# Last block of the second layer: one head after the other instead of both heads together

**Profile.** One profiled execution on the slowest core, in us unless ns is written; L12 is line 12 of the kernel. 1 busy time (PEld: TensorE's weight loads), 2 busy tenths in 40 slices (PEclk: granted clock), 3 DMA queues, 4 the chain that ended last, 5 costly groups with the idle time before them and its releaser, 6 DMA issues.

```text
span 3092.3 us, 96415 instructions
## 1 busy us (share of the span) xinstructions
PE 2927.6 (95%) x40717; PEld 2517.0 (81%) x40717; DVE 2730.3 (88%) x2726; ACT 1507.2 (49%) x2278; POOL 512.6 (17%) x460
## 2 busy tenths in 40 slices
PE   3999999999999999999959999999999999999994
PEld 3766777666677666677659999999999999999994
DVE  5899889999988999988979999989899998989992
ACT  6777777777777777777743020302112030210204
POOL 7033222333312333312210000000000000000000
PEclk7999999999999999999979999999999999999997
DMA  8867778877777878677222222323222223322220
GB/s 133 105 93 97 96 100 103 100 107 103 101 95 98 103 106 105 100 95 99 59 77 48 62 55 62 69 56 69 52 72 55 55 69 62 69 48 56 54 49 7
DMA packets 601363, 243.10 MB, mean 79 GB/s; under 512 B 545296, under 2 KB 562192, under 8 KB 601120
## 3 DMA queue, kind: packets, MB, share of 16 engines
q0 software_dynamic: 41376, 92.41, 25.8%
q1 hardware_dynamic: 538496, 138.71, 22.3%
q10 hardware_dynamic: 21248, 8.40, 1.4%
HBM read 293.87 MB, written 79.83 MB: 121 GB/s over the span
## 4 chain that ended last, share of the span: by engine, by line
PE 75%; DVE 15%; issue 3%; ACT 3%; POOL 2%; DMA 1%; SPq 0%; DVEq 0%; ACTq 0%; POOLq 0%
PE acc L1108 46%; PE acc L1093 14%; PE acc L1079 13%; DVE ep_sb L839 7%; DVE ep_sb L849 6%; ACT ep_sb L642 1%; PE aux L1169 1%; PE aux L1148 1%; DMA m_sb<-mask_scratch 1%; DVE oc L859 1%; PE aux L1158 1%; DVE es L798 0%; DMA mask_scratch<-in_adj_dram 0%; POOL v L441 0%; POOL rstd L431 0%
## 5 line engine op out<-in xcount | busy, mean ns | idle before, releaser
L1108 PE MATMUL acc<-v,ep_sb 128*128 (+1 forms) x24576 | 1417.0, 220 | 14.2 <-issue 14.2
L1108 PEld LDWEIGHTS acc<-v,ep_sb 128*128 128x128 f16 x24576 | 1414.6, 98 | 14.9 <-issue 14.6
L963 DVE SCALAR_TENSOR_TENSOR ep_sb<-v_raw,xT_hi,m_sb 128x1024 f32<-128x1024 f32 x1024 | 1257.7, 1281 | 101.4 <-PE acc L1108 97.0
L1093 PEld LDWEIGHTS acc<-v_raw,ep_sb 128*128 128x128 f16 x12288 | 737.6, 98 | 192.9 <-issue 61.9
L1093 PE MATMUL acc<-v_raw,ep_sb 128*128 128x129 f16 (+1 forms) x12288 | 794.1, 220 | 39.3 <-DVE ep_sb L839 39.1
L849 DVE TENSOR_TENSOR ep_sb<-ep_sb,m_sb 128x1024 f32<-128x1024 f32 x512 | 672.2, 1313 | 128.7 <-ACT ep_sb L642 126.0
L642 ACT ACTIVATE ep_sb<-acc,beta_n,beta_s 128x1024 f32<-128x1024 f32 x512 | 617.4, 1206 | 251.8 <-PE acc L1079 222.8
L839 DVE TENSOR_TENSOR ep_sb<-ep_sb 128x1024 f16<-128x1024 f32 x512 | 661.8, 1293 | 0.0
L650 ACT CAST ep_sb<-ep_sb 128x1024 f16<-128x1024 f32 x512 | 530.7, 1036 | 72.9 <-DVE ep_sb L849 67.9
L1079 PE MATMUL acc<-xT_hi,xT_lo 128*128 128x512 f16 x1024 | 388.4, 379 | 0.0
L1079 PE MATMUL acc<-xT_lo,xT_hi 128*128 128x512 f16 x1024 | 388.3, 379 | 0.0
(11 more groups left out here) (134 smaller groups left out, 1210.0 us busy)
## 6 DMA issues: line engine op xcount, KB each, us to landing
mask_scratch<-in_adj_dram POOLq DMA_DIRECT2D x64, 1024.0 KB, 15.5
v_raw<-weight_scratch POOLq DMA_DIRECT2D x8, 1024.0 KB, 7.2
v<-in_x_dram SPq DMA_DIRECT2D x8, 512.0 KB, 6.4
m_sb<-mask_scratch SPq DMA_TRANSPOSE x256, 4.2
xb<-in_x_dram ACTq DMA_DIRECT2D x16, 256.0 KB, 7.4
x_scratch<-xb POOLq DMA_DIRECT2D x16, 256.0 KB, 2.7
h_scratch<-hb POOLq DMA_DIRECT2D x16, 256.0 KB, 3.9
xT_hi<-h_scratch POOLq DMA_DIRECT2D x8, 512.0 KB, 5.2
```

The source lines that it names most:

```text
L963: ins = dve.scalar_tensor_tensor(out=p1[:, u, k, :], in0=w_pair[b % 2][:, k, :], scalar=c_pair[:, k, ds(jt, 1)], in1=mask_at(q, u), op0=AL ...
L1093: ins = pe.matmul(acc0(t), tile_columns(p_16[:, r, wh, s * BLK:(s + 1) * BLK], t), v0[:, ds((q * UNR + u) * (2 * VP) + vh * VP, VW)], star ...
L1108: ins = pe.matmul(acc1(i), p1_half[:, u, k, t * P:(t + 1) * P, 1 - wh], v1_16[:, ds(jt * 2 * HW + (2 * k + vh) * VP, VW)], start=(first an ...
```

**Starting point.**

- time, median of 3 (lowest, highest): 3093.86 us (3093.01, 3093.89)
- the profiled execution: its time, its span: 3094.16 us, 3092.3 us
- TensorE, VectorE, ScalarE, GpSimd busy, share of the span: 95%, 88%, 49%, 17%
- 2800 to 2860: PE, DVE, ACT busy of 60.0 us: 60.0, 55.1, 4.1
- last value matmul ends: 3037.3 us
- epilogue of the last block, along the chain, us: copies 0.66, reciprocal 0.26, scaling 4.79, residual 2.30, sums 4.79, squares 6.27, power 2.92, normalising 6.27
- then two rounds, us: transposes 1.98 and 1.95, evictions 1.21 each; output matmuls 3.80 and 3.54, relu 1.03, exp 1.06, elu 1.23; two adds of 0.7 end the second
- last store issued, end of the span: 3088.9 us, 3092.3 us
- granted TensorE clock: 2980 to 3020, 3040 to 3060, 3060 to 3092: 1.00, 0.57, 0.61

**Task.**

```python
def _L1_gnn_ref(x, adj, ff0_w, ff1_w, attn_w, g1, b1, g2, b2):
    x_norm = _ln(x, g1, b1)
    mask = (adj > 0) | jnp.eye(n, dtype=bool)
    h_next = 0
    for i in range(K):
        h = x_norm @ ff0_w[i].T
        e = leaky_relu((h @ attn_w[i, :c])[:, None] + (h @ attn_w[i, c:])[None, :])
        atten = softmax(where(mask, e, NEG), axis=1)
        att = atten @ h + x
        att = _ln(att, g2, b2)
        h_next = h_next + elu(att @ ff1_w[i].T) / K
    return h_next
h = jnp.maximum(_layernorm(x, axis=-1), 0.0)
x = x + _L1_gnn_ref(h, adj, ...)
```

**Patch.** The last block goes over all 64 key tiles for head 0, then over all 64 for head 1, so its masks are loaded twice: 32 turns, each with half the products and matmuls of a turn before. They are written out one by one, without loops. The epilogue of block 7 is spread over these turns as before, and behind it head 0's own epilogue; head 1's runs after the last turn. For both heads the mean and variance come from bn_stats and bn_aggr on VectorE, division and residual are one instruction per row tile on VectorE, and of head 1 half of the row tiles are normalised on VectorE. Head 0's elu and the residual are put into the output tile (`ob_all`) early, and head 1 adds its part. `stats`, which is called here, was there before:

```diff
@@ -230,6 +238,9 @@
             return acc[:, 4 + t // 2, (t % 2) * VW:(t % 2 + 1) * VW]
 
         w_T_psum = aux[0:KN // 2, 0, 0:2 * P].rearrange("p (s n) -> p s n", s=2)
+
+        LB = NB1 - 1
+        HEAD_BANKS = [[(0, 3), (3, 6), (6, 8)], [(8, 9), (9, 12), (12, 15), (15, 16)]]
 
         def acc1(i):
             return acc[:, i // 3, (i % 3) * VW:(i % 3 + 1) * VW]
...
@@ -381,11 +401,16 @@
                     sp.wait_ge(p_made, S1 // 2 + (q - MBUF + 1) * UNR1)
                 load_mask1(0, q)
             sp.wait_ge(own_last, 16)
-            with sp.Fori(1, NB1) as b:
+            with sp.Fori(1, LB) as b:
                 with sp.Fori(0, NQ1) as q:
                     sp.wait_ge(mask_in, (NB * NQ + b * NQ1 + q) * 16)
                     sp.wait_ge(p_made, S1 // 2 + (b * NQ1 + q - MBUF + 1) * UNR1)
                     load_mask1(b, q)
+            for k in range(K):
+                with sp.Fori(0, NQ1) as q:
+                    sp.wait_ge(mask_in, (NB * NQ + (LB + k) * NQ1 + q) * 16)
+                    sp.wait_ge(p_made, S1 // 2 + ((LB + k) * NQ1 + q - MBUF + 1) * UNR1)
+                    load_mask1(LB, q)
 
 
         @block.gpsimd
@@ -555,7 +580,7 @@
             pool.wait_ge(pv_done, S1)
             load_h1(0)
             load_x1(0)
-            for n in range(1, NB1 + 1):
+            for n in range(1, NB1):
                 if n + 1 < NB1:
                     pool.wait_ge(p_made, S1 // 2 + n * NT)
                     load_weights(n + 1)
@@ -567,8 +592,16 @@
                 if n < NB1:
                     pool.wait_ge(ob_done, 2 * n)
                     load_x1(n)
+            for k in range(K):
+                pool.wait_ge(hs2_done, (k + 1) * TPB1)
+                link(pool.tensor_scalar(hvar[:], hs2[:, :, 1], LN_EPS, None, ALU.add), hvar_done, k + 1)
+                pool.tensor_tensor(hrstd[:], hvar[:], neg_half1[:, 0:TPB1], ALU.pow).then_inc(hrstd_done, 1)
+                pool.wait_ge(hrstd_done, k + 1)
+                link(pool.tensor_tensor(hmean[:], hs2[:, :, 0], hrstd[:], ALU.mult), hmean_done, k + 1)
+                pool.tensor_scalar(hshift[:], hmean[:], -1.0, None, ALU.mult).then_inc(hshift_done, 1)
             for i in range(2):
-                pool.wait_ge(out_stored[i], NB1 * 16)
+                pool.wait_ge(out_stored[i], LB * 16)
+            pool.wait_ge(last_stored, 32)
 
 
         @block.scalar
@@ -776,11 +809,37 @@
             act.wait_ge(factors_done, 3 * K)
             for c in range(NCH):
                 scale_values(c)
-            for n in range(1, NB1 + 1):
+            for n in range(1, NB1):
                 sums1(n)
                 att_sums(n)
                 att_norm(n)
                 elu_exp(n)
+
+            flat_aux = aux[:, :, :].rearrange("p b n -> p (b n)")
+            for k in range(K):
+                for j, (lo, hi) in enumerate(HEAD_BANKS[k]):
+                    if j < len(HEAD_BANKS[k]) - 1:
+                        act.wait_ge(head_bank, 2 * k + j + 1)
+                    else:
+                        act.wait_ge(pv_done, S1 + (LB + k + 1) * NT)
+                    act.copy(oc1_flat[:, lo * VW:hi * VW], acc[:, lo // 3, (lo % 3) * VW:(lo % 3 + hi - lo) * VW])\
+                        .then_inc(head_sums, 1)
+                act.wait_ge(hshift_done, k + 1)
+                for t in range(TPB1 if k == 0 else HALF):
+                    i = k * TPB1 + t
+                    act.activation(ta[:, i, :], ta[:, i, :], ACT.Identity, bias=hshift[:, t:t + 1],
+                                   scale=hrstd[:, t:t + 1]).then_inc(head_norm, 1)
+                act.wait_ge(headT_psum, k + 1)
+                normalised(lnT[:, k, :], flat_aux, 2).then_inc(headT_done, 1)
+                act.wait_ge(yh_mm, k + 1)
+                act.activation(yhead.rearrange("p t d -> p (t d)"), flat_aux, ACT.Relu, scale=-1.0).then_inc(yh_neg, 1)
+                act.wait_ge(yh_neg, k + 1)
+                act.activation(yhead, yhead, ACT.Exp, scale=-1.0).then_inc(yh_exp, 1)
+            for i in range(2):
+                act.wait_ge(all_done, i + 1)
+                row = LB * BLK1 + i * HALF * P
+                act.dma_start(out[row:row + HALF * P, :].rearrange("(t p) d -> p t d", p=P),
+                              ob_all[:, i * HALF:(i + 1) * HALF, :]).then_inc(last_stored, 16)
 
 
         @block.vector
@@ -1017,15 +1076,79 @@
                 if q == 0:
                     dve.wait_ge(w_in[0], 16)
                 turn1(0, q)
-            for b in range(1, NB1):
+            for b in range(1, LB):
                 dve.wait_ge(w_in[b % 2], (b // 2 + 1) * 16)
                 for lo, hi, step in STEPS1:
                     repeat(dve, lo, hi, lambda q: turn1(b, q))
                     if step:
                         step(b)
-            for lo, hi, step in STEPS1:
-                if step:
-                    step(NB1)
+
+            def head_turn(k, q):
+                for u in range(UNR1):
+                    jt = q * UNR1 + u
+                    if u == 0:
+                        dve.wait_ge(mask_in, (NB * NQ + (LB + k) * NQ1 + q + 1) * 16)
+                    dve.wait_ge(pv_done, S1 + (LB + k) * NT + jt - PRING + 1)
+                    dve.scalar_tensor_tensor(
+                        out=p1[:, u, k, :], in0=w_pair[LB % 2][:, k, :], scalar=c_pair[:, k, ds(jt, 1)],
+                        in1=mask_at(q, u), op0=ALU.max, op1=ALU.mult).then_inc(p_made, 1)
+
+            def head_sums_in(k):
+
+                dve.wait_ge(head_sums, 3 if k == 0 else 7)
+                dve.reciprocal(rl1[:, k * TPB1:(k + 1) * TPB1], oc1[:, k * TPB1:(k + 1) * TPB1, D])\
+                    .then_inc(head_rl, 1)
+                dve.wait_ge(head_rl, k + 1)
+                dve.wait_ge(h1_back, NB1 * 16)
+                for t in range(TPB1):
+                    i = k * TPB1 + t
+                    ins = dve.scalar_tensor_tensor(out=ta[:, i, :], in0=oc1[:, i, 0:D], scalar=rl1[:, i:i + 1],
+                                                   in1=hb1[:, t, :], op0=ALU.mult, op1=ALU.add)
+                ins.then_inc(head_att, 1)
+
+            def head_stats(k):
+                dve.wait_ge(head_att, k + 1)
+                stats(ta[:, k * TPB1:(k + 1) * TPB1], TPB1, hs6, hs2, hs6_done, hs2_done, (k + 1) * TPB1)
+
+            def head_elu(k):
+
+                dve.wait_ge(yh_exp, k + 1)
+                flat = yhead.rearrange("p t d -> p (t d)")
+                dve.scalar_tensor_tensor(out=flat, in0=aux[:, :, :].rearrange("p b n -> p (b n)"), scalar=0.0, in1=flat,
+                                         op0=ALU.max, op1=ALU.add).then_inc(yh_elu, 1)
+                dve.wait_ge(yh_elu, k + 1)
+
+            def first_head(_):
+                head_elu(0)
+                for i in range(2):
+                    dve.wait_ge(out_stored[i], LB * 16)
+                dve.tensor_scalar(ob_all, yhead, -float(K), 1.0 / K, ALU.add, ALU.mult).then_inc(first_half, 1)
+                dve.wait_ge(first_half, 1)
+                dve.wait_ge(x1_back, NB1 * 16)
+                dve.tensor_tensor(ob_all, ob_all, xb1, ALU.add).then_inc(first_rest, 1)
+
+            LAST_STEPS = {1: lambda: inverse_sums(LB), 3: lambda: add_rows(LB), 7: lambda: deviations1(LB),
+                          9: lambda: shifts1(LB), 13: lambda: elu_half(LB, 0), 16: lambda: elu_half(LB, 1),
+                          18: lambda: head_sums_in(0), 20: lambda: head_stats(0), 29: lambda: first_head(0)}
+            dve.wait_ge(w_in[LB % 2], (LB // 2 + 1) * 16)
+            for k in range(K):
+                for q in range(NQ1):
+                    head_turn(k, q)
+                    if k * NQ1 + q in LAST_STEPS:
+                        LAST_STEPS[k * NQ1 + q]()
+            head_sums_in(1)
+            head_stats(1)
+            dve.wait_ge(hrstd_done, 2)
+            for t in range(HALF, TPB1):
+                i = TPB1 + t
+                dve.tensor_scalar(ta[:, i, :], ta[:, i, :], hs2[:, t, 0:1], hrstd[:, t:t + 1],
+                                  ALU.subtract, ALU.mult).then_inc(head_norm, 1)
+            head_elu(1)
+            dve.wait_ge(first_rest, 1)
+            for i in range(2):
+                part = slice(i * HALF, (i + 1) * HALF)
+                dve.scalar_tensor_tensor(out=ob_all[:, part, :], in0=yhead[:, part, :], scalar=1.0 / K,
+                                         in1=ob_all[:, part, :], op0=ALU.mult, op1=ALU.add).then_inc(all_done, 1)
 
 
         @block.tensor
@@ -1215,16 +1338,60 @@
             pe.wait_ge(v1_lo, K * NCH)
             turn1(0, NQ1 - 2)
             turn1(0, NQ1 - 1, last=True)
-            for b in range(1, NB1):
+            for b in range(1, LB):
                 turn1(b, 0, free=lambda i: pe.wait_ge(sums1_out, (b - 1) * BANKS + i + 1))
                 for lo, hi, step in STEPS1:
                     repeat(pe, lo, hi, lambda q: turn1(b, q))
                     if step:
                         step(b)
```

(67 more changed lines are left out.)

**After the run.** The kernel now needs 0.52% less time.

| | before | after |
|---|---|---|
| time, median of 12 runs each | 3093.32 us | 3075.56 us |
| lowest | 3092.17 us | 3074.24 us |
| profiled execution: time, span | 3094.16, 3092.3 us | 3074.62, 3073.1 us |
| last value matmul ends | 3037.3 us | 3047.4 us |
| from there to the end | 55.0 us | 25.7 us |

The ratio is 0.9948, 95% interval 0.9939 to 0.9957: faster, by 16 us by the ratio and 18 by the medians, where 25.6 were forecast. The two differ because of the spread after: seven runs took 3074.2 to 3075.7 us, the profiled one among them, four 3077.9 to 3079.4 (three of these with a mean granted clock of 0.982, all others 0.986 to 0.989) and one 3089.8, and no trace shows what the last five spent more. The block's length before is worked out: 3,072 matmuls at the 57.4 ns of the earlier trace rows, and 5.4 us of transposes and output matmuls. TensorE shows no idle time from 2855.7 to 3037.3.

What follows compares the result with a forecast made beforehand. The last block was taken to be bound by TensorE, followed by a serial 55 us chain. Cutting that to 24.6 saves 30.4 us; less 1.8 and 3.0 given back, 25.6 net, so 3068 us, range 3061 to 3077.

Steps and rivals of the forecast that it cites:

- the serial epilogue after the last matmul: After the last value matmul: 55 us for sixteen row tiles becomes 24.6 for head 1's eight, saving 30.4.
- the masks keep up: Mask queue, last block: masks wanted every 5.5 us, queue spends 4.8 per mask, so it keeps up narrowly.
- The rival by which each load takes 6.6 us: Mask loads, last block: 32 turns take 211 us instead of 176, time ends near 3103; slower given 0.03.
- what the block gives back: Last block, before the tail: 1.8 us of head 0's TensorE work and 3.0 of stalls, off the 30.4 saved.
- head 0's work on TensorE: Last block: head 0's transposes and matmuls, now inside the block, cost 1.8 us on TensorE.
- waits for VectorE's products: TensorE, last block: 3 us of stalls where steps outrun VectorE's lead of about 2.9 us, likeliest after turn 20.
- The output matmuls: Tail, TensorE: head 1's eight matmuls after the transposes and eviction, 1.9 us at the lower clock.
- eight scale-and-add instructions: Tail, head 1's eight row tiles: estimated at 0.2 us each, 1.6 us.
- bn_stats: Tail, head 1: eight take 2.2 us, part of what replaces 4.79 + 6.27 of sums and squares on ScalarE.
- bn_aggr: Tail, head 1: eight take 1.2 us, part of what replaces 4.79 + 6.27 of sums and squares on ScalarE.

**Why the prediction was right in its direction and too large in its size.**

The forecast was a saving of 25.6 us, 3068 us, in a range of 3061 to 3077. Measured were 3075.6 us by the median, which is inside the range, and 16 us saved (13 to 19) by the ratio to the kernel before, which from 3093.9 puts the time at 3078, just outside it.

**The main cause of the gain, and it was forecast: the serial epilogue after the last matmul covers one head instead of two.** From the last value matmul to the end the kernel took 55.0 us before and 25.7 after. The forecast for the second was 24.6. Two runs separate its parts. With only the statistics moved to VectorE, both heads together, the kernel saved 7.3 us of time and 6.5 of tail. With one head at a time but the statistics on ScalarE, and the two pauses named below removed, it saved 20.5 of time, and its tail was 29.1 us; putting the statistics on VectorE in that same kernel shortened the tail by a further 3.5. So the split carries most of it. Of the 25.9 us by which the tail is shorter with the old statistics, 2.8 are, by an estimate from the chains, two smaller parts of the change that no run took apart (division and residual in one VectorE instruction, normalising shared with VectorE).

**Right: the masks keep up.** Loaded twice, they are wanted every 5.5 us. The loads landed in 4.2 us (4.1 before), the mask queue spent 36.0 us waiting for free buffers, and nothing waited for a mask in the block. The rival by which each load takes 6.6 us and the kernel becomes slower did not come about.

**The step that failed: what the block gives back.** The forecast gave 1.8 us to head 0's work on TensorE and 3.0 to waits for VectorE's products, 4.8 in all. The block grew by 11.6. Its terms:

- The forecast had no waits that come from the order and place of steps, and these are the largest. TensorE paused 2.3 us behind turn 9, for ScalarE's 16 normalisings of block 7's epilogue, which take 6.3 us. The shifts that start them (VectorE) and the transposes that need them (TensorE) stand behind the same turn, so there is only VectorE's lead over TensorE for them, 4.3 us here. Before, the transposes stood one turn of 11 us further on and began 19.4 us after the shifts. The lead itself has halved, from 8.6 us (TensorE began the transposes at 2921.9 us, so turn 4 ended 11.0 earlier, and the shifts started at 2902.25): it is held in key tiles, and one of these now keeps TensorE 1.38 us instead of 2.76. That both steps stand behind turn 9 could be read from the two tables of steps in the diff. With the transposes one turn later the pause was gone.
- TensorE paused 4.4 us at the change of heads. Head 1's first tile shares a bank with head 0's last two, so it needs ScalarE's copies. These stood in ScalarE's queue behind a store that waits for VectorE's elu of block 7, which VectorE does only after its products of turn 16, the first of head 1. The copy began 0.04 us after the store was issued, 4.4 us after the last sum of head 0 was there. The Trainium skill says the same of the queue: in "TensorE: Matmul & The Clock Gate", opening table, the queues of ScalarE, VectorE and GpSimd are strictly first in, first out. By that rule, and by the trace, an engine that is idle for 7.7 us is not free. With the copies ahead of the store in the queue the pause was gone.
- 1.6 us were matmuls at the lower clock (1.2 GHz) behind that pause: 171 of them took 11.39 us instead of 9.81, where the forecast had no term.
- Head 0's transposes and output matmuls took 0.88 + 1.84 = 2.7 us, not 1.8: the forecast took eight output matmuls as half of a row of the trace that already held only eight, each recorded twice (x16).
- Waits for VectorE's products, the only give-back that was forecast as a wait, were 0.4 us and not 3.0. The pauses hid part of them: with both removed they were 1.9, in four pieces of at most 0.6 behind turns 13, 18, 20 and 29.

With the transposes one turn later and the copies ahead of the store, the block took 186.9 us and the kernel 3068.3 us. The forecast time is thus that of a kernel with both orders mended; on the kernel as it is, it left out 6.6 us of pauses and the clock behind them. That it fits so closely there (3068.3 against 3068) is in part luck: the waits for products were 1.9 us and not 3.0, head 0's work on TensorE 2.7 and not 1.8, the tail 25.6 and not 24.6. Either edit by itself gave less than its pause. The transposes alone made the block 0.7 us shorter, which does not show in the time (3075.6): 0.6 us became a wait for VectorE, and the clock cost 1.0 more at the change of heads. The copies alone gave 3072.7: the clock then fell behind the first pause, which cost 1.6 us.

**In the tail, errors that cancel in part,** to 25.7 us against 24.6. The output matmuls took 3.7 us and not 1.9, by the same misreading, and eight scale-and-add instructions 2.2 and not 1.6. Against that, bn_stats took 1.65 and not 2.2, bn_aggr 0.56 and not 1.2: the mean duration of one (0.27 and 0.16 us) was multiplied by the count, while back to back their durations overlap. The busy time of the same rows before shows it: 13.8 us for 64 bn_stats and 11.8 for 128 bn_aggr are 0.22 and 0.09 us each.

What stays open: why the clock stayed at the upper level behind the pause of 2.3 us in one kernel and fell in another with the same pause.

**What to carry to other kernels.**

Splitting the last block so that only half of an epilogue is left after the last matmul pays by the length of that epilogue, here from 55 to 29 us with the old statistics and to 26 with the new, and the other half can hide in the block. When turns are made shorter, go through every pair of producer and consumer that is placed by turn number and compare the distance in us, not in turns, with what lies between; a lead that a ring of tiles gives shrinks with the time per tile as well. Look at what else stands ahead in the queue of each engine at the point where a new dependence begins (here copies behind a store). Price a run of short instructions by the group's busy time over its count, and count matmuls in the code before halving a row.

**What the runs showed of the hardware.**

A short pause of TensorE can cost more than itself. Behind pauses of 4.4 us the granted clock was 0.73 and 0.54 over the next 5.5 us in two kernels, and 1.6 and 2.5 us were lost there (171 matmuls in 11.39 and 12.36 us instead of 9.81). Behind a pause of 2.3 us it fell in one kernel (0.80 over 2912 to 2920, 1.6 us lost) and not in another (1.00). The waits of 0.6 us in the kernel with both edits were followed by no fall. Read in steps of 1 us from 2955.5, the granted clock of the changed kernel was 0.50, 0.50, 0.50, 0.99 and 1.00: the 0.73 over 5.5 us is some 3 us at the lower level and the rest at the upper. The Trainium skill, "TensorE: Matmul & The Clock Gate", part 1, has the same two states, 1.2 and 2.4 GHz, and these rows agree with it.
